# The causal mask of the score columns: a TensorE product with the identity, or an addition by VectorE in the PSUM bank

## The chip, the cores and the metric

The kernel runs on all 8 cores of one Trainium2 chip, one launch, no exchange between the cores. The metric is the device time of the slowest core in microseconds (us), as a median of a few executions. A profile is one execution, taken by the hardware profiler; its span goes from a core's first to its last instruction.

## The reference

One transformer block in parallel form: a layer norm without weights, attention with 16 query heads of 128 over one shared key and value head, and a gated feed-forward, both on the normalised input, added to the residual.

```python
xn = layernorm(x)                                  # (4, 2048, 2048)
q = (xn @ Wq).reshape(4, 2048, 16, 128); k = xn @ Wk; v = xn @ Wv
scores = einsum('bihd,bjd->bhij', q, k) / sqrt(128)
scores = where(j <= i, scores, -inf)               # causal
attn = softmax(scores) @ v @ Wo + bo
ffn = (silu(xn @ w_gate.T) * (xn @ w_up.T)) @ w_down.T      # hidden 8192
return x + attn + ffn
```

## The kernel before

Two cores share one batch element. Each takes every second row as its own (1024 rows, 8 tiles of 128 queries) and computes keys and values for all 2048. Keys are interleaved by pairs of tiles, so query tile tk (0 to 7) sees 256·(tk+1) keys, and only the last 256 of these need a mask: a 128x256 bf16 tile `mask_sb` of 0 and -1e30 that is the same for every query tile of a core.

The stream of work is written by hand. After a prologue (layer norm, transposes, keys and values, the first gate and up products) the program is a list of **slots**. A slot is 16 matmuls of 128x512 into one of four ring banks (`group`, L390: a gate, up or query product), and ahead of it TensorE does a **burst** (`burst`): one piece of attention. After each 16 slots of the feed-forward comes a back phase (L457), 128 matmuls that VectorE adds into `y_sb` (L672).

Attention is cut into 192 pieces ("subs"), one for each slot: a head, a query tile, and up to 1024 key columns; for tk of 4 and more a query tile has two pieces, c=0 with 1024 columns and c=1 with the rest. Two heads of the same tk follow each other, the first and the second head of a pair. For piece n:

- burst n, `scores`: the score matmuls (L406, one or two of up to 512 columns) into the two banks `score2`; if the piece is the last of its query tile, a further matmul (L409) of the identity with `mask_sb` accumulates onto the last 256 columns. The last matmul raises `p_s`. There is one `score2`, so `scores` first waits for `a_exp`, the exponential of piece n-1;
- VectorE, `row_max`: waits for `p_s`, takes the negated row maximum (L626, or for c=1 L629 and then the minimum with the first piece's, L631), raises `v_max`;
- ScalarE, `exps`: for c=1 a small exponential (L534), then exp over the whole piece with the row sum (L535), whose last instruction reads the accumulator and raises `a_exp`;
- VectorE, one slot later, `normalise`: scales the probabilities (L649 to L662);
- burst n+3: transposes of the probabilities (L420) into `turn`; VectorE copies them to `probsT` (L639); one burst later, after the second head of a pair, the products with v (L432).

VectorE's order within a slot is: `row_max` of this slot's piece, the copy of `turn`, the gate or up elementwise step of the group before (L614 or L618), `normalise` of the piece before. 128 of the 192 pieces are last of their query tile and have the mask: all pieces of tk 0 to 3 and the c=1 pieces of tk 4 to 7.

Of the kernel before, what the change touches and what calls it, by code (L numbers as in the profile page):

```python
# [137 lines left out]
def build_nc():  # L138
# [16 lines left out]
    with contextlib.ExitStack() as ctx:  # L155
        def sbuf(name, cols, dt):
            return ctx.enter_context(nc.sbuf_tensor(name, [128, cols], dt))

        def psum(name, cols, dt):
            return ctx.enter_context(nc.psum_tensor(name, [128, cols], dt))  # L160

        def sem(name):
            return ctx.enter_context(nc.semaphore(name))
# [3 lines left out]
        kT = sbuf("kT", 2048, BF16)  # L167
# [9 lines left out]
        id_sb = sbuf("id_sb", 128, BF16)  # L177
        mask_sb = sbuf("mask_sb", 256, BF16)
# [5 lines left out]
        score2 = psum("score2", 1024, F32)  # L184
# [15 lines left out]
        def qa(head, tk, n=128):  # L200
            at = head // 4 % 2 * 4096 + head % 4 * 1024 + tk * 128
            return qaT[:, at:at + n]
# [9 lines left out]
        def st(sub, col):  # L212
            at = sub.unit % N_STAT * 8 + col
            return stats[:, at:at + 1]
# [3 lines left out]
        def negm(sub):  # L218
            return st(sub, NEGM + sub.c)
# [30 lines left out]

        p_ring, v_ring, a_ring, a_tanh = sem("p_ring"), sem("v_ring"), sem("a_ring"), sem("a_tanh")

        p_s, v_raw, v_max, a_exp = sem("p_s"), sem("v_raw"), sem("v_max"), sem("a_exp")
        v_z, v_rec, v_f0, v_scale = sem("v_z"), sem("v_rec"), sem("v_f0"), sem("v_scale")
        p_pt, v_pt, p_av, a_av = sem("p_pt"), sem("v_pt"), sem("p_av"), sem("a_av")

# [85 lines left out]
        def tensor_program(E):  # L342
# [52 lines left out]
            def scores(sub):  # L395
                if sub.n:
                    E.wait_ge(a_exp, sub.n)
                else:
                    E.wait_ge(a_k, 16)
                    E.wait_ge(a_v, 16)  # L400
                if sub.tk % 4 == 0 and sub.c == 0:
                    E.wait_ge(a_ring, C.q_n[sub.head, sub.tk // 4])
                for lo in range(0, sub.cols, 512):
                    hi = min(lo + 512, sub.cols)
                    diagonal = sub.last and hi == sub.cols
                    mm = E.matmul(score2[:, lo:hi], qa(sub.head, sub.tk),  # L406
                                  kT[:, sub.key0 + lo: sub.key0 + hi], start=True, stop=not diagonal)
                    if diagonal:
                        mm = E.matmul(score2[:, hi - 256:hi], id_sb[:, :], mask_sb[:, :],  # L409
                                      start=False, stop=True)  # L410
                mm.then_inc(p_s, 1)

            def turn_probs(sub):
# [22 lines left out]
            def burst(j):  # L436
                if j in C.score_at:
                    scores(C.score_at[j])
                if j in C.turn_at:
                    turn_probs(C.turn_at[j])  # L440
                if j in C.av_at:
                    attend(C.av_at[j])
# [142 lines left out]
        def vector_program(E):  # L585
# [36 lines left out]

            def row_max(sub):
                E.wait_ge(p_s, sub.n + 1)
                if sub.c == 0:
                    E.reduce_max(negm(sub), score2[:, 0:sub.cols], axis=AX.X, negate=True).then_inc(v_max, 1)  # L626
                else:
                    raw[0] += 1
                    E.reduce_max(st(sub, NEGX), score2[:, 0:sub.cols], axis=AX.X, negate=True).then_inc(v_raw, 1)  # L629
                    E.wait_ge(v_raw, raw[0])  # L630
                    E.tensor_tensor(negm(sub), st(sub, NEGX), st(sub, NEGM), op=ALU.min).then_inc(v_max, 1)  # L631
# [66 lines left out]
            for kind, what in C.phases[2:]:  # L698
                if kind == "slots":
                    for i in range(len(what)):  # L700
                        if j in C.score_at:
                            row_max(C.score_at[j])
                        if j in C.turn_at:
                            pt_out(C.turn_at[j])
                        if i:
                            after_group(j - 1)
                            if j - 1 in C.unit_end_at:
                                normalise(C.unit_end_at[j - 1])
                        j += 1
                    after_group(j - 1)  # L710
                    if j - 1 in C.unit_end_at:
                        normalise(C.unit_end_at[j - 1])
                else:
                    back(kind, what)
# [81 lines left out]
```

## Time and profile before

| | |
|---|---|
| median of 3 executions | 1897.26 us |
| the profiled execution | 1896.66 us, span of its slowest core 1895.1 us |
| spans of the 8 cores | 1889.2 to 1895.1 us |
| TensorE (PE) busy | 1798.1 us, 95% |
| VectorE (DVE) busy | 1047.4 us, 55% |
| ScalarE (ACT) busy | 371.7 us, 20% |
| granted TensorE clock, mean | 0.987 on the slowest core |

The slots with attention run from 249 to 1480 us of the span. Of the page, the busy shares tell which engine is full; the chain that ended last tells which one the end hangs on; the groups by line give the duration of one instruction of each kind. In the timeline each row is an instruction or a merged run of them, with its start, its length, and the idle time of its engine before it with the releaser. A matmul's length there includes its pipeline, so what a matmul costs TensorE is read from one start to the next.

### The profile page before, as it was taken

What the parts mean: (1) busy time and instruction counts of PE and PEld (TensorE: products, weight loads), DVE (VectorE), ACT (ScalarE), POOL (GpSimd) and SP (SyncE); (2) the same over time, 40 slices, a digit from 0 to 9 for tenths busy, and PEclk for the clock granted to TensorE, in tenths of its full rate; (3) what the DMA queues carried; (4) which work ended last, traced back from release to release, by engine and by line L of the source; (5) the groups of instructions that cost most, each with busy time, mean ns of one, the idle gap of its engine ahead of it and who ended that gap; (6) DMA issues with size and microseconds to landing.
All of it is one profiled execution on the core that took longest, in us unless ns stands there. A gap on an engine that the chain in (4) does not pass through costs nothing.

```text
span 1895.1 us, 28205 instructions; the slowest of 8 cores (1889.2 to 1895.1 us)
## 1 busy us (share of the span) xinstructions
PE 1798.1 (95%) x9921; PEld 916.7 (48%) x10112; DVE 1047.4 (55%) x1920; ACT 371.7 (20%) x737; POOL 132.1 (7%) x194
## 2 busy tenths in 40 slices
PE   2865899999999999999999999999999999999998
PEld 2543345554555445545545455445555444444444
DVE  3442436655566674676675655676566444534425
ACT  2432022222322113311213132112222000000000
POOL 1006100000000000000000000000000000000000
PEclk9988899999999999999999999999999999999999
DMA  9460643433334315324443333324434344344334
GB/s 249 109 156 23 113 79 55 79 56 68 59 54 79 67 34 96 61 40 73 81 74 58 68 57 62 72 40 73 79 56 78 56 89 74 71 79 78 56 67 178
DMA packets 27782, 146.62 MB, mean 77 GB/s; under 512 B 3200, under 2 KB 3328, under 8 KB 21760
## 3 DMA queue, kind: packets, MB, share of 16 engines
q0 software_dynamic: 23760, 118.50, 35.9%
q1 hardware_dynamic: 3600, 26.22, 4.0%
q8 instruction: 87, 1.43, 0.3%
q14 instruction: 47, 0.39, 0.1%
q10 hardware_dynamic: 288, 0.10, 0.0%
HBM read 254.90 MB, written 8.39 MB: 139 GB/s over the span
## 4 chain that ended last, share of the span: by engine, by line
PE 92%; DMA 2%; POOL 2%; issue 1%; DVE 1%; ACT 1%; DVEq 0%; SPq 0%; ACTq 0%; POOLq 0%
PE ring L390 51%; PE ring L457 29%; PE turn L420 3%; PE score L406 3%; PE avps L432 3%; POOL y_sb L330 2%; DMA probsT<-x_oth 1%; DMA qaT<-wkv_l 1%; PE score L409 1%; PE score L371 1%; DVE ln_st L589 1%; DMA y_sb<-x_own 1%; PE score L377 1%; ACT probs L493 0%; PE turn L358 0%
## 5 line engine op out<-in xcount | busy, mean ns | idle before, releaser
L390 PE MATMUL ring<-xnT,gu_ring 128*128 128x512 bf16 x4469 | 1012.0, 379 | 7.2 <-DVE qaT L602 0.2
L390 PEld LDWEIGHTS ring<-xnT,gu_ring 128*128 128x128 bf16 x4608 | 445.1, 98 | 496.2 <-issue 0.5
L672 DVE TENSOR_TENSOR y_sb<-y_sb,ring 128x512 f32<-128x512 f32 x640 | 436.0, 687 | 130.0 <-PE ring L457 101.1
L457 PE MATMUL ring<-wd_sb,hact 128*128 128x512 bf16 x2012 | 445.5, 381 | 25.8 <-DVE y_sb L672 23.9
L457 PEld LDWEIGHTS ring<-wd_sb,hact 128*128 128x128 bf16 x2048 | 200.7, 98 | 267.6 <-issue 28.0
L535 ACT ACTIVATE probs<-score,stats 128x1024 bf16<-128x1024 f32 (+2 forms) x192 | 171.8, 895 | 640.3 <-DVE stats L626 639.4
L626 DVE TENSOR_REDUCE stats<-score 128x1 f32<-128x1024 f32 (+3 forms) x128 | 131.1, 1024 | 290.6 <-PE score L409 157.1
L516 ACT ACTIVATE gated<-ring 128x512 f32<-128x512 f32 x128 | 76.4, 597 | 511.2 <-PE ring L390 507.0
L618 DVE SCALAR_TENSOR_TENSOR hact<-gated,ring 128x512 bf16<-128x512 f32 x128 | 87.3, 682 | 128.9 <-PE ring L390 128.9
L614 DVE SCALAR_TENSOR_TENSOR gated<-gated,ring 128x512 f32<-128x512 f32 x128 | 87.1, 681 | 125.3 <-ACT gated L516 125.2
L457 PE MATMUL ring<-wd_sb,qaT 128*128 128x512 bf16 x502 | 110.6, 379 | 0.5
L639 DVE COPY probsT<-turn 128x1024 bf16<-128x1024 bf16 (+2 forms) x192 | 106.0, 552 | 8.8 <-PE turn L420 6.9
L420 PE MATMUL turn<-id_sb,probs 128*128 128x128 bf16 x1152 | 95.6, 219 | 0.0
L406 PE MATMUL score<-kT,qaT 128*128 128x512 bf16 (+1 forms) x314 | 92.3, 357 | 0.6
L420 PEld LDWEIGHTS turn<-id_sb,probs 128*128 128x128 bf16 x1152 | 79.4, 98 | 27.0 <-issue 2.8
L629 DVE TENSOR_REDUCE stats<-score 128x1 f32<-128x256 f32 (+3 forms) x64 | 52.8, 825 | 63.5 <-PE score L409 63.5
L457 PEld LDWEIGHTS ring<-wd_sb,qaT 128*128 128x128 bf16 x512 | 50.1, 98 | 60.4
L432 PE MATMUL avps<-probsT,v_sb 128*128 128x256 bf16 x576 | 73.3, 273 | 0.0
L289 POOL DMA_DIRECT2D gu_ring<-wu_l x64 | 34.0, 531 | 484.5 <-PE ring L390 484.5
L289 POOL DMA_DIRECT2D gu_ring<-wg_l x64 | 34.0, 531 | 445.5 <-PE ring L390 411.1
L432 PEld LDWEIGHTS avps<-probsT,v_sb 128*128 128x128 bf16 x576 | 53.7, 98 | 5.3
L406 PEld LDWEIGHTS score<-kT,qaT 128*128 128x128 bf16 x320 | 31.2, 98 | 37.9 <-issue 0.3
(51 smaller groups left out, 582.0 us busy)
## 6 DMA issues: line engine op xcount, KB each, us to landing
gu_ring<-wg_l POOLq DMA_DIRECT2D x64, 512.0 KB, 5.1
gu_ring<-wu_l POOLq DMA_DIRECT2D x64, 512.0 KB, 5.1
wd_sb<-wd_l POOLq DMA_DIRECT2D x16, 2048.0 KB, 15.1
y_sb<-x_own SPq DMA_DIRECT2D x8, 1024.0 KB, 21.5
probsT<-x_oth SPq DMA_DIRECT2D x8, 1024.0 KB, 7.5
gu_ring<-wq_l POOLq DMA_DIRECT2D x16, 512.0 KB, 5.1
wd_sb<-wo_l POOLq DMA_DIRECT2D x4, 2048.0 KB, 15.7
y<-y_sb SPq DMA_DIRECT2D x8, 1024.0 KB, 3.9
```

Source lines behind the costliest of these rows:

```text
L390: mm = E.matmul(out, w[:, dc * 128:(dc + 1) * 128], xnT[:, dc * 1024 + th * 512: dc * 1024 + (th + 1) * 512], start=(dc == 0), stop=(dc == ...
L406: mm = E.matmul(score2[:, lo:hi], qa(sub.head, sub.tk), kT[:, sub.key0 + lo: sub.key0 + hi], start=True, stop=not diagonal)
L420: mm = E.transpose(turn[:, q8 * 128:(q8 + 1) * 128], prob(sub)[:, q8 * 128:(q8 + 1) * 128], id_sb[:, :])
L432: mm = E.matmul(avps[:, 0:256], v_sb[:, jt * 128:(jt + 1) * 128], pair_T(pair)[:, jt, :, :], start=(jt == 0), stop=(jt == n - 1))
L457: mm = E.matmul(out, lhs, wd_sb[:, i * 2048 + es * 512: i * 2048 + (es + 1) * 512], start=(i == 0), stop=(i == 3))
L516: E.activation(gated[:, (n - 1) % 2 * 512:((n - 1) % 2 + 1) * 512], ring[k % N_RING], AF.Tanh, scale=0.5).then_inc(a_tanh, 1)
L535: E.activation(prob(sub), score2[:, 0:sub.cols], AF.Exp, bias=negm(sub), accum_out=zsum(sub)).then_inc(a_exp, 1)
L614: E.scalar_tensor_tensor(buf, buf, 1.0, ring[k % N_RING], ALU.add, ALU.mult).then_inc(v_ring, 1)
L618: E.scalar_tensor_tensor(hact[:, hq * 1024 + th * 512: hq * 1024 + (th + 1) * 512], buf, 0.5, ring[k % N_RING], ALU.mult, ALU.mult).then_i ...
L626: E.reduce_max(negm(sub), score2[:, 0:sub.cols], axis=AX.X, negate=True).then_inc(v_max, 1)
L639: E.tensor_copy(pair_T(sub.pair)[:, j0:j0 + n, sub.hh, :], turn[:, 0:sub.cols].rearrange("p (jt q) -> p jt q", q=128)).then_inc(v_pt, 1)
L672: E.tensor_add(ysl, ysl, ring[k % N_RING]).then_inc(v_ring, 1)
```

## The change

The matmul L409 is gone. In `row_max` VectorE first adds `mask_sb` to the last 256 score columns in the bank, in place, waits for that addition (a new semaphore `v_mask`), and then takes the row maximum as before. `p_s` is now raised by the last score matmul itself, which closes its own accumulation.

```diff
                 for lo in range(0, sub.cols, 512):
                     hi = min(lo + 512, sub.cols)
-                    diagonal = sub.last and hi == sub.cols
                     mm = E.matmul(score2[:, lo:hi], qa(sub.head, sub.tk),
-                                  kT[:, sub.key0 + lo: sub.key0 + hi], start=True, stop=not diagonal)
-                    if diagonal:
-                        mm = E.matmul(score2[:, hi - 256:hi], id_sb[:, :], mask_sb[:, :],
-                                      start=False, stop=True)
+                                  kT[:, sub.key0 + lo: sub.key0 + hi], start=True, stop=True)
                 mm.then_inc(p_s, 1)
...
             def row_max(sub):
                 E.wait_ge(p_s, sub.n + 1)
+                if sub.last:
+                    diagonal = score2[:, sub.cols - 256:sub.cols]
+                    E.tensor_add(diagonal, diagonal, mask_sb[:, :]).then_inc(v_mask, 1)
+                    E.wait_ge(v_mask, sub.unit + 1)
                 if sub.c == 0:
```

No other instruction changes its place. On TensorE, in the bursts of tk=1 and tk=2 of a pair of heads (score, then transposes `turn`, then the products `avps`, then the slot's group `ring`), before:

```order
188 L390 MATMUL ring<-xnT,gu_ring 128x512 x16
189 L406 MATMUL score<-kT,qaT 128x512
190 L409 MATMUL score<-mask_sb,id_sb 128x256
191 L420 MATMUL turn<-id_sb,probs 128x128 x2
192 L432 MATMUL avps<-probsT,v_sb 128x256 x16
```

and of the change, at the same place:

```order
169 L391 MATMUL ring<-xnT,gu_ring 128x512 x16
170 L406 MATMUL score<-kT,qaT 128x512
171 L417 MATMUL turn<-id_sb,probs 128x128 x2
172 L429 MATMUL avps<-probsT,v_sb 128x256 x16
```

The row between score and transposes is gone, and nothing else moved. On VectorE, two slots of the change, the c=1 piece of tk=7, first head (with the wait of each instruction), and the unmasked c=0 piece after it:

```order
240 L624 TENSOR_TENSOR score<-score,mask_sb 128x256 [waits p_s]
241 L630 TENSOR_REDUCE stats<-score 128x1 [waits v_mask]
242 L632 TENSOR_TENSOR stats<-stats 128x1 [waits v_raw]
243 L640 COPY probsT<-turn 128x8x128 [waits p_pt,p_av]
244 L611 SCALAR_TENSOR_TENSOR gated<-gated,ring 128x512 [waits a_tanh]
245 L627 TENSOR_REDUCE stats<-score 128x1 [waits p_s]
246 L640 COPY probsT<-turn 128x6x128 [waits p_pt,p_av]
```

The addition stands ahead of the masked piece's maximum and takes over its wait for `p_s`; everything that VectorE does later in the slot is behind it.

## Rows read from the trace of the kernel before

**Rows 1.** The page: span, busy time of TensorE, chain by engine.

```profile
span 1895.1 us, 28205 instructions; the slowest of 8 cores (1889.2 to 1895.1 us)
...
PE 1798.1 (95%) x9921; PEld 916.7 (48%) x10112; DVE 1047.4 (55%) x1920; ACT 371.7 (20%) x737; POOL 132.1 (7%) x194
...
PE 92%; DMA 2%; POOL 2%; issue 1%; DVE 1%; ACT 1%; DVEq 0%; SPq 0%; ACTq 0%; POOLq 0%
```

**Rows 2.** Waits: who waited for whom, us in total, times, longest.

```profile
ACT probs L535 <- DVE stats L626: 639.4, 122, 32.3
...
PEld score L406 <- issue: 0.3, 1, 0.3
```

**Rows 3.** Groups by form: count, busy us, mean ns, idle before.

```profile
L672 DVE TENSOR_TENSOR y_sb<-y_sb,ring 128x512 f32<-128x512 f32 x640 | 436.0, 687 | 130.0 <-PE ring L457 101.1 <-POOL y_sb L330 27.4
L626 DVE TENSOR_REDUCE stats<-score 128x1 f32<-128x1024 f32 x80 | 97.9, 1224 | 162.0 <-PE score L406 133.5 <-PE score L409 28.5
...
L409 PE MATMUL score<-mask_sb,id_sb 128*128 128x256 bf16 x128 | 34.9, 273 | 0.0
...
L626 DVE TENSOR_REDUCE stats<-score 128x1 f32<-128x256 f32 x16 | 6.8, 424 | 53.4 <-PE score L409 53.4
```

**Rows 4.** Timeline, 801 to 812 us: a masked c=1 piece of tk=7, first head.

```profile
801.86 0.21 DVE L649 SCALAR_TENSOR_TENSOR stats<-stats 128x1 f32<-128x1 f32 x1
...
802.17 0.16 DVE L652 RECIPROCAL stats<-stats 128x1 f32<-128x1 f32 x1
...
803.18 0.59 PE L406 MATMUL score<-kT,qaT 128*128 128x512 bf16 x2
...
803.61 0.27 PE L409 MATMUL score<-mask_sb,id_sb 128*128 128x256 bf16 x1
...
803.72 0.61 PE L420 MATMUL turn<-id_sb,probs 128*128 128x128 bf16 x8
803.99 1.23 DVE L629 TENSOR_REDUCE stats<-score 128x1 f32<-128x1024 f32 x1 [0.66 <-PE score L409]
...
806.10 0.68 DVE L614 SCALAR_TENSOR_TENSOR gated<-gated,ring 128x512 f32<-128x512 f32 x1
806.83 0.19 ACT L535 ACTIVATION_READ_ACCUMULATOR probs<-score,stats 128x1 f32 x1
...
807.62 0.59 PE L406 MATMUL score<-kT,qaT 128*128 128x512 bf16 x2
...
808.05 0.50 PE L420 MATMUL turn<-id_sb,probs 128*128 128x128 bf16 x6
...
808.32 1.23 DVE L626 TENSOR_REDUCE stats<-score 128x1 f32<-128x1024 f32 x1 [1.54 <-PE score L406]
...
811.84 0.59 PE L406 MATMUL score<-kT,qaT 128*128 128x512 bf16 x2
```

**Rows 5.** Timeline, 994 to 999 us: the same slot, VectorE 0.46 us late.

```profile
994.44 0.59 PE L406 MATMUL score<-kT,qaT 128*128 128x512 bf16 x2
...
998.58 0.19 ACT L535 ACTIVATION_READ_ACCUMULATOR probs<-score,stats 128x1 f32 x1
...
998.91 0.59 PE L406 MATMUL score<-kT,qaT 128*128 128x512 bf16 x2
```

**Rows 6.** Timeline, 411 to 413 us: after the piece of tk=3, first head.

```profile
411.85 0.19 ACT L535 ACTIVATION_READ_ACCUMULATOR probs<-score,stats 128x1 f32 x1
...
412.87 0.59 PE L406 MATMUL score<-kT,qaT 128*128 128x512 bf16 x2
```

**Rows 7.** Timeline, 787 to 790 us: after the c=1 piece of tk=6, first head.

```profile
787.93 0.19 ACT L535 ACTIVATION_READ_ACCUMULATOR probs<-score,stats 128x1 f32 x1
...
789.21 0.59 PE L406 MATMUL score<-kT,qaT 128*128 128x512 bf16 x2
```

**Rows 8.** Timeline, 402 to 405 us: after the piece of tk=2, first head.

```profile
402.94 0.19 ACT L535 ACTIVATION_READ_ACCUMULATOR probs<-score,stats 128x1 f32 x1
...
404.32 0.49 PE L406 MATMUL score<-kT,qaT 128*128 128x512 bf16 x2
```

More of the change, by code:

```diff
@@ L251, in build_nc @@
         p_ring, v_ring, a_ring, a_tanh = sem("p_ring"), sem("v_ring"), sem("a_ring"), sem("a_tanh")
-        p_s, v_raw, v_max, a_exp = sem("p_s"), sem("v_raw"), sem("v_max"), sem("a_exp")
+        p_s, v_mask, v_raw, v_max = sem("p_s"), sem("v_mask"), sem("v_raw"), sem("v_max")
+        a_exp = sem("a_exp")
         v_z, v_rec, v_f0, v_scale = sem("v_z"), sem("v_rec"), sem("v_f0"), sem("v_scale")
```

## The prediction

> **What bounds the kernel now.** I read the page first: TensorE is busy 95% of the span, and the chain that ended last is 92% TensorE [rows 1]. So TensorE's own instructions set the time, as long as nothing it waits for comes late. Next the waits: ScalarE waits long for VectorE's row maxima, and that costs nothing; what the reader is to look for is a row in which TensorE waits for a piece of attention. In 192 pieces there is one of 0.3 us [rows 2]. So in the attention slots TensorE is never held up by more than a trace. Then the timeline of single slots, for two things: what a masked slot costs TensorE more than another, and how much time is left between the end of a piece's exponential and the moment at which TensorE wants to overwrite the score banks. The change takes from the first and spends from the second.
>
> **What it removes.** One matmul of 256 columns in each of 128 masked pieces [rows 3]. Its cost is not its 273 ns, which include the pipeline, but from its start to that of the next: 803.61 to 803.72, 0.11 us [rows 4]. The check is the slot length. From the first score matmul of the masked slot to that of the next slot it is 807.62 - 803.18 = 4.44 us with 8 transposes; the unmasked slot after it takes 811.84 - 807.62 = 4.22 us with 6 [rows 4]. The difference of 0.22 is two transposes and the mask product. Eight transposes take 0.445 us: in the masked slot two score matmuls take 803.61 - 803.18 = 0.43 and the group of 16 at the same rate 16 x 0.215 = 3.45, which with 0.11 leaves 4.44 - 0.43 - 0.11 - 3.45 = 0.45, or 0.056 each. So the mask product is 0.22 - 0.11 = 0.11; taking half of a 512-column matmul (0.215), 0.107. The sum is 128 x 0.107 = **13.7 us less on TensorE**. The transposes' first weights loaded under the mask product; in the unmasked slot they follow the second score matmul directly, 808.05 after 807.62, at the same 0.43 as the mask product did (803.61 after 803.18) [rows 4]. So no gap is left where it stood.
>
> **What it adds.** On VectorE one addition of 128x256, f32 in and out of the bank with a bf16 mask, and a wait before the maximum. No row of before has it. The nearest is the addition L672 with 512 columns, 687 ns. For the slope the maximum: (1224 - 424) / 768 = 1.04 ns a column [rows 3]. So the addition with 256 columns is 687 - 256 x 1.04 = **0.42 us**. Bounds: below, the columns alone, 0.27; above, as long as the addition of 512, 0.69 (should writing into the bank be dear). The wait: after L649, which ends at 802.07, L652 starts at 802.17 [rows 4], a dependent pair of this engine like the one to come, so **0.10 us**. The delay of the maximum, and so of the exponential, is 0.42 + 0.10 = 0.52 us (from 0.37 to 0.79). It counts from `p_s`, which comes 0.107 us earlier with the rest of the burst, as the next slot's start does too, so that this part cancels.
>
> A rule says otherwise of the wait. VectorE: DVE Perf Modes, section "The DRAIN you can't avoid", in the Trainium skill, has it that a semaphore after each operation costs nothing extra over the flush between operations. By that the delay would be only the addition, 0.42 us, and the sum below would lose its stall. The row decides for me, 0.10 us.
>
> **How much time there is.** In the tightest slot the exponential ends at 806.83 + 0.19 = 807.02 and the next score matmul starts at 807.62 [rows 4]. How close can these come? One slot of the same kind shows it, in which VectorE was late: end at 998.77, next score at 998.91, that is 0.14 us, and this slot lasted 4.47 us for 4.44 [rows 5]. So the slack is 807.62 - 807.02 - 0.14 = 0.46 us for the c=1 piece of tk=7, first head. Likewise 412.87 - 412.04 - 0.14 = 0.69 us for tk=3, first head [rows 6]; 789.21 - 788.12 - 0.14 = 0.95 for c=1 of tk=6, first head [rows 7]; 404.32 - 403.13 - 0.14 = 1.05 for tk=2, first head [rows 8]. Each of the four comes 8 times; the second head of a pair is followed by a burst with the products with v ahead of its group, or by a back phase, and has more; the rest are smaller pieces. So a delay of 0.52 exceeds the slack only in the first kind, by 0.06: 8 x 0.06 = **0.5 us of stalls**.
>
> **What else is behind the addition.** On VectorE the copy of `turn`, the gate step and `normalise` of the piece before move back by 0.5 us. `turn` is wanted in the next burst: the copy ends no later than about 0.1 us after the gate step starts (806.10), now near 806.7, and the transposes start at 808.05 [rows 4]. The ring bank that the gate step frees is wanted four groups later, and the scaled probabilities two bursts later. VectorE is free again before the next maximum, since it idles 0.66 us before the one and 1.54 us before the other [rows 4]; the delay in the masked slot is taken out of the 1.54. So these cost nothing; if that cover were gone, the price would be the same 0.5 us once more in each such slot. DMA is untouched: the queues carry the same transfers, asked for at most 14 us earlier over the whole span.
>
> **The sum.** The profiled execution took 1896.66 us. 1896.66 - 13.7 + 0.5 = 1883.5 us. The median of before, 1897.26, is 0.6 us above its profiled execution; with that it is 1884.1, and I say **1884**.
>
> **The rivals.**
> - *All hidden.* The delay stays under 0.46 us (an addition near its lower bound, or no cost for the wait): 1897.3 - 13.7 = 1883.6. For it: the slack that is missing is only 0.06. Hardly to be told from the forecast.
> - *A dear addition.* 0.69 us, as the addition of 512 columns. Then the delay is 0.79 and the stalls are 8 x (0.79 - 0.46) + 8 x (0.79 - 0.69) = 3.4 us: 1897.3 - 13.7 + 3.4 = 1887. For it: no row shows VectorE writing into a score bank. Against: the length follows the columns, in the maxima at least [rows 3].
> - *The round trip becomes the bound, and the kernel is slower than before.* In the four kinds above TensorE waits for the exponential in each slot. The stalls are 8 x (4 d - 3.15) for a delay d above 1.05 us, and they eat the 13.7 us when d = 1.22, an addition with its wait at 2.3 times what I take. At d = 1.5 it would be 22.8 us from these alone, some 1907 us and more. Against: no VectorE row of that width is near it, 0.42 us for 256 columns of maximum [rows 3].
> - *The change doesn't free TensorE.* Where the mask product only filled time in which the transposes' weights had to load, its going gives a gap instead: 1897 us, within 1 us. Against: the unmasked slot, which has no such gap [rows 4].
>
> **How the numbers follow.** The forecast 0.70, all hidden 0.10, a dear addition 0.12, the round trip 0.03, no freeing 0.05. The range holds the first three, and on both sides some 4 us for the spread of medians: 1879 to 1892. A change of 2% here is 38 us, about what a measurement of this kernel surely tells from none. Faster by that would need three times what TensorE is rid of: 0.01. Slower by 38 us needs 52 us of stalls, 0.4 us in each of the 128 masked pieces: 0.02. Within 2%: 0.97.
>
> **What would show it.** In the profile after: TensorE's busy time lower by about 14 us and no line for the mask product; the addition near 0.42 us x128 with the maximum 0.10 us behind it; ScalarE's exponential in the tk=7 slot ending near 0.42 us later against the burst's start; rows in which TensorE waits before the scores, at most some tenths of a us each and about 8 of them; masked slots that last 0.107 us less than before (tk=7, first head: 4.33 to 4.39 us for 4.44). It would be wrong if the addition took 0.7 us or more, if the group matmuls waited for ring banks, or if the granted clock in the slots fell.

## The result and the profile after

The change takes 1888.66 us (median of 5 executions) for 1897.26 us before: ratio 0.9953, 95% interval 0.9939 to 0.9968. That is 8.6 us less, where the sum had 13.2. Run again beside other kernels it gave 1888.15 us for 1897.32, ratio 0.9951 (0.9938 to 0.9965). In some executions of every kernel one half of the chip shows a lower granted clock and takes longer (2223.72 us in one of the change's); the measured times here and below are medians of the others.

The profiled execution of the change took 1888.87 us. Its page, the rows that answer to [rows 1], and the waits that answer to [rows 2] (who waited for whom: us in total, times, longest):

```profile
span 1887.3 us, 28396 instructions; the slowest of 8 cores (1881.3 to 1887.3 us)
...
PE 1797.7 (95%) x9984; PEld 902.1 (48%) x9984; DVE 1101.8 (58%) x2048; ACT 371.0 (20%) x737; POOL 132.2 (7%) x194
...
PE 92%; DMA 2%; POOL 2%; DVE 1%; issue 1%; ACT 1%; DVEq 0%; ACTq 0%; SPq 0%; POOLq 0%
```

```profile
PEld turn L417 <- issue: 17.1, 51, 0.9
...
PEld score L406 <- issue: 4.4, 16, 0.5
PE turn L417 <- DVE probs L659: 1.1, 3, 0.4
```

TensorE's busy time hardly fell on this core, 1798.1 to 1797.7, because the trace of before lacks some matmul records there (L390 x4469 of 4608) and that of the change has all. On core 1, where both are complete, it fell from 1806.7 to 1796.4. The weight loads are complete in both, and fell by the 128 that are gone (10112 to 9984). The waits are the news. Weight loads ahead of scores came late 16 times, which was forecast in kind. Weight loads ahead of the transposes came late 51 times, 17.1 us in total, which was not. The before trace has the same row with 2.8 us, 15 times:

```profile
PEld turn L420 <- issue: 2.8, 15, 0.3
```

The releaser reads "issue" and the engine PEld, so this isn't found by looking for TensorE behind VectorE. The idle time of the weight loads isn't a loss one to one either, since they run ahead of the matmuls; what is lost is read from the matmuls' starts, below.

The addition itself (by form; count, busy us, mean ns, idle before):

```profile
L624 DVE TENSOR_TENSOR score<-score,mask_sb 128x256 f32<-128x256 f32 x128 | 55.4, 433 | 176.7 <-PE score L406 176.6
```

433 ns, for the 0.42 us taken from [rows 3].

Where in the span did the time go? The rows of the score matmuls give the start of the first and of the last one. On core 2, before and after:

```profile
L406 PE MATMUL score<-kT,qaT x314: 272/379/379, 249.3 to 1466.7; 128*128 128x512 bf16 x125, 128*128 128x256 bf16 x32
```

```profile
L406 PE MATMUL score<-kT,qaT x320: 272/379/379, 251.3 to 1459.0; 128*128 128x512 bf16 x144, 128*128 128x256 bf16 x16
```

So the attention slots took 1466.7 - 249.3 = 1217.4 us before and 1459.0 - 251.3 = 1207.7 after, 9.7 us less, and 9.9 less as a mean over the 8 cores (1217.4 and 1207.55; no core is further than 0.15 from it). The tail behind them is equal within 0.1 us (428.4 and 428.3). The start is not: the slowest core's first score came at 249.3 us before and at 251.3 after. This length, attention slots, is the ruler for all that follows, as a mean over the cores: single cores lie within 0.2 us of it, and in the change's two profiles the mean is the same to 0.1 us, where the total carries the start with it.

**The slot in which the saving vanished.** Timeline of before, the c=1 piece of tk=4, second head (its scores have one matmul of 256 columns), and the transposes of the burst:

```profile
594.08 0.48 DVE L658 TENSOR_SCALAR probs<-probs,stats 128x1024 bf16<-128x1024 bf16 x1
594.31 0.10 PEld L406 LDWEIGHTS score<-kT,qaT 128*128 128x128 bf16 x1
594.52 0.27 PE L406 MATMUL score<-kT,qaT 128*128 128x256 bf16 x1
594.52 0.10 PEld L409 LDWEIGHTS score<-mask_sb,id_sb 128*128 128x128 bf16 x1
594.63 0.27 PE L409 MATMUL score<-mask_sb,id_sb 128*128 128x256 bf16 x1
594.79 0.46 PEld L420 LDWEIGHTS turn<-id_sb,probs 128*128 128x128 bf16 x8 [0.17 <-issue]
594.82 0.61 PE L420 MATMUL turn<-id_sb,probs 128*128 128x128 bf16 x8
```

The same slot of the change:

```profile
593.05 0.48 DVE L659 TENSOR_SCALAR probs<-probs,stats 128x1024 bf16<-128x1024 bf16 x1
593.27 0.10 PEld L406 LDWEIGHTS score<-kT,qaT 128*128 128x128 bf16 x1
593.48 0.27 PE L406 MATMUL score<-kT,qaT 128*128 128x256 bf16 x1
593.75 0.46 PEld L417 LDWEIGHTS turn<-id_sb,probs 128*128 128x128 bf16 x8 [0.39 <-issue]
593.78 0.61 PE L417 MATMUL turn<-id_sb,probs 128*128 128x128 bf16 x8
593.86 0.43 DVE L624 TENSOR_TENSOR score<-score,mask_sb 128x256 f32<-128x256 f32 x1 [0.34 <-PE score L406]
...
594.40 0.42 DVE L630 TENSOR_REDUCE stats<-score 128x1 f32<-128x256 f32 x1
```

From the score matmul to the transposes it is 0.30 us in both (594.82 - 594.52 and 593.78 - 593.48). What sets it is VectorE's scaling of these very probabilities: it ends at 594.56 and at 593.53, and the transposes start 0.26 and 0.25 us later. In before the mask product ran inside this wait and cost nothing; without it 0.19 us of the 0.30 are idle. VectorE was not late through the addition here: the piece before, whose slot holds the scaling, is a c=0 piece and has no mask.

### The profile page after: what moved, and what is told of

Same layout as the page of the kernel before. It is cut to its first block, busy times and chain, and to the rows that moved or that the text cites. A ratio compares the mean times of both kernels' runs of the same rounds, so it can differ in the third digit from the quotient of the medians.

```text
span 1887.3 us, 28396 instructions; the slowest of 8 cores (1881.3 to 1887.3 us)
## 1 busy us (share of the span) xinstructions
PE 1797.7 (95%) x9984; PEld 902.1 (48%) x9984; DVE 1101.8 (58%) x2048; ACT 371.0 (20%) x737; POOL 132.2 (7%) x194
## 4 chain that ended last, share of the span: by engine, by line
PE 92%; DMA 2%; POOL 2%; DVE 1%; issue 1%; ACT 1%; DVEq 0%; ACTq 0%; SPq 0%; POOLq 0%
PE ring L391 51%; PE ring L454 29%; PE turn L417 4%; PE avps L429 3%; PE score L406 3%; POOL y_sb L331 2%; DMA probsT<-x_oth 1%; DMA qaT<-wkv_l 1%; PE score L372 1%; DVE ln_st L586 1%; DMA y_sb<-x_own 1%; PE score L378 1%; ACT probs L490 0%; PE turn L359 0%; PE avps L359 0%
## 5 line engine op out<-in xcount | busy, mean ns | idle before, releaser
L391 PE MATMUL ring<-xnT,gu_ring 128*128 128x512 bf16 x4608 | 1029.8, 379 | 0.0
L611 DVE SCALAR_TENSOR_TENSOR gated<-gated,ring 128x512 f32<-128x512 f32 x128 | 87.2, 681 | 125.1 <-ACT gated L513 125.1
L624 DVE TENSOR_TENSOR score<-score,mask_sb 128x256 f32<-128x256 f32 x128 | 55.4, 433 | 176.7 <-PE score L406 176.6
L417 PEld LDWEIGHTS turn<-id_sb,probs 128*128 128x128 bf16 x1152 | 77.3, 97 | 45.9 <-issue 17.1
```

The source lines that it names most:

```text
L391: mm = E.matmul(out, w[:, dc * 128:(dc + 1) * 128], xnT[:, dc * 1024 + th * 512: dc * 1024 + (th + 1) * 512], start=(dc == 0), stop=(dc == ...
L417: mm = E.transpose(turn[:, q8 * 128:(q8 + 1) * 128], prob(sub)[:, q8 * 128:(q8 + 1) * 128], id_sb[:, :])
L611: E.scalar_tensor_tensor(buf, buf, 1.0, ring[k % N_RING], ALU.add, ALU.mult).then_inc(v_ring, 1)
```

## The experiments

Three hypotheses stood against each other for the missing 4.6 us. A: the round trip through the addition. B: the transposes' wait for scaled probabilities. C: the start of the span. Each run was also compared on the ruler, the attention slots. For a table by slot I took, on core 2, the time from each burst's first weight load to the next burst's, subtracted that of before, and added the 0.107 us that a masked slot should save; summed by kind of slot this is what each kind lost (us, 7 or 8 slots of a kind; the tk=7 row is the masked slot with the one behind it, since a late weight load moves time from one to the other; the kinds left out make up at most 0.3 in all, but for the last column, whose others the text tells):

```
kind of slot                    change   neither  attend first  scale first  twice
tk=0 second head                  0.78    -0.03        0.83        -0.02      2.80
tk=4 second head, c=1             0.99     0.66       -0.45        -0.48      0.66
tk=5 second head, c=1             0.97     0.44       -0.02         0.00      0.41
tk=6 second head, c=1             0.46     0.51       -0.01        -0.02      0.94
tk=7 second head, c=1             0.27     0.26        0.00        -0.03      0.25
tk=7 first head, c=1, and next    0.59     0.23        0.60         0.61      4.90
```

**Neither product nor addition.** The addition taken out of the change:

```diff
                 E.wait_ge(p_s, sub.n + 1)
-                if sub.last:
-                    diagonal = score2[:, sub.cols - 256:sub.cols]
-                    E.tensor_add(diagonal, diagonal, mask_sb[:, :]).then_inc(v_mask, 1)
-                    E.wait_ge(v_mask, sub.unit + 1)
```

> The change without its addition: no mask product on TensorE and no addition on VectorE. The mask is left out of the computation; nothing else is. Before took 1897.5 us, the change 1888.7. Theory A (round trip): what the change lacks of the 13.7 us is the addition's delay of the exponential. Then it is gone here and the full 13.7 come out: 1883.8 us. Theory B (scaling): the mask product had covered a wait of the transposes for the scaled probabilities (v_scale), which VectorE finishes late in the slot before, with or without an addition; its going lays this wait bare in the second head's c=1 bursts of tk 4 to 6, worth about 2.4 us. Then this takes about 1886 us, and TensorE still waits before transposes there. Theory C (prologue): the loss lies ahead of the attention slots and is a matter of the execution: then this comes to 1883.8 as well, with some execution-to-execution spread.

Measured: 1885.10 us, ratio 0.9946 (0.9929 to 0.9962); attention slots 1205.8 us, 11.6 less than before. The transposes still wait:

```profile
PEld turn L417 <- issue: 14.6, 44, 0.5
...
PEld score L406 <- issue: 0.3, 1, 0.3
```

So the removal alone brings 11.6 and not 13.7, and 1207.55 - 1205.8 leaves 1.75 us for the addition. A as the whole cause falls, and so does C, which gave the same 1883.8; B's part is there without any addition, 0.66 + 0.44 + 0.51 + 0.26 = 1.9 us. The waits ahead of the scores went with the addition (16 to 1).

**The addition alone.** The mask product put back into the change:

```diff
+                    diagonal = sub.last and hi == sub.cols
                     mm = E.matmul(score2[:, lo:hi], qa(sub.head, sub.tk),
-                                  kT[:, sub.key0 + lo: sub.key0 + hi], start=True, stop=True)
+                                  kT[:, sub.key0 + lo: sub.key0 + hi], start=True, stop=not diagonal)
+                    if diagonal:
+                        mm = E.matmul(score2[:, hi - 256:hi], id_sb[:, :], mask_sb[:, :],
+                                      start=False, stop=True)
```

> The addition alone: the mask product stays on TensorE and VectorE adds the mask as well (a masked score is then -2e30 instead of -1e30). Both theories: the addition costs the round trip in the c=1 piece of tk=7, first head, 8 x 0.07 us by the change's trace, with the product in place: 1898.1 us, 0.6 above before. Theory A, if the addition is what costs the missing 4 to 5 us: 1902 us. Theory B: no more than 1898.5, as the product still covers the transposes' wait.

Measured: 1898.68 us, ratio 1.0009 (1.0000 to 1.0018); attention slots 1218.95 us, 1.5 more than before. On core 2 its 1.6 us are 0.6 of round trip in the tk=7 slots and three single slots with 0.3 to 0.4 us each, in which VectorE itself paused (last section). This is above my 0.6, by those three. The four kernels with and without the two parts, in attention slots: before 1217.4; addition alone +1.5; removal alone -11.6; both -9.9. The parts nearly add.

**The products with v ahead of the transposes.** In the burst:

```diff
-                if j in C.turn_at:
-                    turn_probs(C.turn_at[j])
                 if j in C.av_at:
                     attend(C.av_at[j])
+                if j in C.turn_at:
+                    turn_probs(C.turn_at[j])
```

> The change with one step moved: in a burst that has both, the products with v (attend) are issued ahead of the transposes instead of behind them. They need nothing that the slot's VectorE work makes, and they take 0.9 to 1.6 us, more than the wait for the scaled probabilities. Theory B: the waits before transposes in the second head's c=1 bursts are gone, 0.99 + 0.97 + 0.46 + 0.27 = 2.7 us less: 1886.0 us; what is left are the waits in the second head of tk=0, which have no products with v (0.8 us), and the round trip (0.6 us). Theory A: no change, 1888.7 us.

Measured: 1883.70 us, ratio 0.9929 (0.9916 to 0.9943); attention slots 1204.5 us, 3.1 less than the change (2.7 forecast). The same slot as above:

```profile
591.70 0.48 DVE L659 TENSOR_SCALAR probs<-probs,stats 128x1024 bf16<-128x1024 bf16 x1
...
592.13 0.27 PE L406 MATMUL score<-kT,qaT 128*128 128x256 bf16 x1
592.14 0.86 PEld L429 LDWEIGHTS avps<-probsT,v_sb 128*128 128x128 bf16 x8
592.24 1.04 PE L429 MATMUL avps<-probsT,v_sb 128*128 128x256 bf16 x8
...
593.12 0.61 PE L417 MATMUL turn<-id_sb,probs 128*128 128x128 bf16 x8
```

The products with v start 0.11 us after the score matmul, and when the transposes' turn comes at 593.12 the scaling has been done since 592.18. In the tk=4 slots 0.45 us more than the mask product came out, which is the wait that before had already. The total is 5.0 us below the change's 1888.66 and 4.4 below its second measurement; what exceeds 3.1 is for the most part the start of the span, below.

**The addition twice.**

```diff
                     E.tensor_add(diagonal, diagonal, mask_sb[:, :]).then_inc(v_mask, 1)
-                    E.wait_ge(v_mask, sub.unit + 1)
+                    E.wait_ge(v_mask, 2 * sub.unit + 1)
+                    E.tensor_add(diagonal, diagonal, mask_sb[:, :]).then_inc(v_mask, 1)
+                    E.wait_ge(v_mask, 2 * sub.unit + 2)
```

> The change with the addition and its wait done twice on VectorE (a masked score becomes -2e30). The delay of a masked piece's exponential is 1.06 us instead of 0.53. By the slacks of before (0.46, 0.69, 0.95, 1.05 us, 8 times each) the round trip then stalls TensorE 8 x (0.60 + 0.37 + 0.11 + 0.01) = 8.7 us instead of 0.6: 1896.8 us. Theory B adds to this: in the second head of tk=0 the slot before is a masked one, and its scaling comes 0.53 us later still, where the wait is already at its edge: up to 8 x 0.53 = 4 us more, 1900 us or somewhat above. Slacks that are wrong would show as another sum: if the round trip had no part in it, 1889 to 1893 us.

Measured: 1898.44 us, ratio 1.0007 (0.9997 to 1.0017); attention slots 1219.1 us, 11.5 more than the change. The tk=7 kind lost 4.90 us, 0.61 in each of 8 slots, for 0.60 forecast from the slack of 0.46 [rows 4]; tk=3 lost 0.4 each for 0.37 [rows 6]; tk=2 0.01 each, as forecast [rows 8]; tk=6 0.14 each in six slots, for 0.11 [rows 7], and more in two with a pause of VectorE. The second head of tk=0 went from 0.78 to 2.80, half of the 4 us that theory B allowed at most. So the slacks were measured right, the round trip costs what they say, and it is 0.6 us with one addition. The waits, slowest core:

```profile
PEld score L406 <- issue: 20.7, 36, 1.0
PEld turn L417 <- issue: 18.9, 49, 1.0
PE score L406 <- ACT probs L532: 6.1, 18, 0.6
```

**The scaling ahead of the gate step.** On VectorE, from the change:

```diff
                         if i:
-                            after_group(j - 1)
                             if j - 1 in C.unit_end_at:
                                 normalise(C.unit_end_at[j - 1])
+                            after_group(j - 1)
```

> The change with VectorE's scaling of the probabilities (normalise) ahead of the gate or up step of the same slot instead of behind it, so that it ends 0.6 us earlier in the slot; TensorE's order is the change's. Theory B: every wait of the transposes goes, in the second head's c=1 bursts (2.7 us in the change's trace, and about 0.4 us that before has too) and in the second head of tk=0 (0.8 us): 3.9 us less than the change, and 0.8 us less than with the products with v issued first (1884.2): 1883.4 us. Only the round trip's 0.6 us is left. Theory A: 1888.7 us. Against it: the ring bank of the gate step is freed up to 1.7 us later; should that bind, TensorE would wait before group matmuls and the time stays at 1885 or above.

Measured: 1883.63 us (of 1882.84, 1883.63 and 1883.73), ratio 0.9927 (0.9911 to 0.9942); attention slots 1203.6 us on every core, 3.95 less than the change for 3.9 forecast. No row of waits ahead of the attention's transposes is left; what remains is the row ahead of the scores, that of the round trip:

```profile
PEld score L406 <- issue: 4.6, 17, 0.5
```

and the slot:

```profile
585.50 0.48 DVE L659 TENSOR_SCALAR probs<-probs,stats 128x1024 bf16<-128x1024 bf16 x1
585.89 0.68 DVE L611 SCALAR_TENSOR_TENSOR gated<-gated,ring 128x512 f32<-128x512 f32 x1
586.32 0.10 PEld L406 LDWEIGHTS score<-kT,qaT 128*128 128x128 bf16 x1
586.53 0.27 PE L406 MATMUL score<-kT,qaT 128*128 128x256 bf16 x1
586.54 0.54 PEld L417 LDWEIGHTS turn<-id_sb,probs 128*128 128x128 bf16 x8
586.64 0.61 PE L417 MATMUL turn<-id_sb,probs 128*128 128x128 bf16 x8
```

From score to transposes 0.11 us instead of 0.30: the whole 0.107, and the 0.08 that before lost here as well. No ring bank was missed for the later gate step.

**Both moves.** The last diff and that of the products with v, together.

> Both moves together, the products with v ahead of the transposes and the scaling ahead of the gate step. Theory B: they remove the same waits, so they don't add: 1883.4 us, as the scaling first alone. If each removed something of its own, 1880 us.

Measured: 1883.69 us, ratio 0.9927 (0.9915 to 0.9940); attention slots 1203.6 us. They remove the same waits and don't add.

**Before, with the products with v first.** The diff of the products with v, made in the kernel before; nothing else.

> The kernel before, mask product and all, with the products with v issued ahead of the transposes: the control for the move. Theory B: the mask product covers the wait nearly whole, so the move has 0.4 to 1 us to give here: 1896.7 us, against 4.5 us in the change. If the move is good by itself, whatever the mask does: 1893 us.

Measured: 1896.83 us, ratio 0.9997 (0.9987 to 1.0007); attention slots 1217.0 us, 0.45 less than before. The move by itself is worth nothing that a total shows; it is worth 3.1 us once the mask product is gone.

**The change again.**

> The change once more, unaltered, beside the others on one chip. Its attention slots were 9.9 us shorter than before's (mean of the 8 cores of the two profiles), its total 8.7 to 8.8 us; the first score matmul of its slowest core came 2.0 us later. If that lies in the execution (theory C), this gives 1887.6 us, and a profile whose start is not late; if it is the kernel's own, 1888.7 us again.

Measured: 1888.15 us, ratio 0.9951 (0.9938 to 0.9965); attention slots 1207.6 us, the same as in its first profile to 0.1. The first score of its slowest core came at 250.9 us, 251.3 in the first profile, while in the profiles of before and the other seven kernels it came at 249.1 to 250.7. Of the total's shortfall against the ruler, 9.9 - 8.6 = 1.3 us, 0.7 is left (9.9 - 9.2), between the two readings of theory C. The start can be worked out for the executions without a trace too, as the slowest core's span less the ruler and the tail. The means are 249.7 (18 executions) and 250.0 us (12) for before, 251.0 (5) and 250.6 (4) for the change, and 249.4 to 249.9 for the other seven kernels. So it is the start that took 1.3 us from the change's gain the first time and 0.6 the second. Why it came late with this kernel, and not with the others that share its prologue, stays open.

## Why the prediction was right in sign and range, and wrong in size

- **TensorE sets the time, each instruction off it counts.** Held. All of the gain lies in the attention slots.
- **The mask product costs 0.107 us in each of 128 slots.** The price was right; that it is paid in every slot was not. The step that failed stands under "What it removes": "So no gap is left where it stood". I took it from one unmasked slot, with two 512-column scores ahead of its transposes [rows 4], and used it for every kind. At tk=4, second head, there is one score of 256 columns, the transposes come up 0.3 us sooner, and the product stood inside a wait. A row for it was in the trace of before, 15 waits of the transposes' weight loads, 2.8 us. [rows 2] shows the like row for the scores (one wait, 0.3 us) and leaves this one out, so "In 192 pieces there is one of 0.3 us" was a false reading.
- **What else is behind the addition.** "the scaled probabilities two bursts later" was the false term. It holds for one-piece tiles. The c=0 piece of a two-piece tile is scaled only together with its c=1 piece, two slots after its own (the "one slot later" in the description of the kernel holds for a tile's last piece), and its transposes follow in the next burst, about 0.25 us behind the scaling's end. In the second head of tk=0 this meets the addition: there the slot before is a masked one, and the scaling comes later by the addition as well. Mis-sized was thus the term of stalls ahead of transposes: nothing in the sum, 3.5 us by slots (0.78 + 0.99 + 0.97 + 0.46 + 0.27). Of these 1.9 come with the removal alone. Another 1.2 stand in three slots, at 296, 521 and 935 us, behind a pause of VectorE that the added instructions moved there (last section), and 0.4 are the addition's own delay in the second head of tk=0. So of the 1.75 us that the addition cost, its length explains less than half.
- **The addition: 0.42 us and 0.10 us for the wait.** Measured 0.433, and 0.11 from its end to the maximum's start (593.86 + 0.43 to 594.40 above). The rule that a semaphore costs nothing over the flush (VectorE: DVE Perf Modes, "The DRAIN you can't avoid", in the Trainium skill) does not describe this trace: a dependent operation starts 0.10 to 0.11 us after the end of the one before, an independent one, L611 behind L659 in the slot above, at 585.89 where L659 ends at 585.98.
- **The round trip: 8 x 0.06 us.** Held, and confirmed by doubling the addition. In the tightest slot the exponential ends at 804.76 and the next score starts at 804.90, the 0.14 us of [rows 5]; the slot lasted 804.90 - 800.49 = 4.41 us, a little over the 4.33 to 4.39 forecast:

```profile
800.49 0.59 PE L406 MATMUL score<-kT,qaT 128*128 128x512 bf16 x2
...
804.57 0.19 ACT L532 ACTIVATION_READ_ACCUMULATOR probs<-score,stats 128x1 f32 x1
804.87 0.13 PEld L406 LDWEIGHTS score<-kT,qaT 128*128 128x128 bf16 x2 [0.38 <-issue]
804.90 0.59 PE L406 MATMUL score<-kT,qaT 128*128 128x512 bf16 x2
```

- **The rivals.** A dear addition gave 1887 us, near the measured time, and is not what happened: the addition has its forecast length. The round trip as bound fell with the slacks. "The change doesn't free TensorE" was true in part, in some 30 slots of 128 on core 2, and by another way than I gave it: not the transposes' weights but their data came late.
- **The signs of being wrong.** None showed: the addition took 0.433 us, the group matmuls' weight loads have one wait of 0.3 us in the whole trace, and the granted clock is 0.987 on the slowest core as before. The mechanism failed without any of them, by a wait that they did not name.
- **The sum by its terms.** Attention slots: 13.2 us forecast (13.7 - 0.5), 9.9 measured; the difference is the transposes' waits. The total lost another 0.6 to 1.3 us at the start of the span, which no step spoke of and whose cause no run settled. The measured 1888.7 lies above all three cases that the range was made for (1884, 1884, 1887); what kept it inside was the 4 us added for the spread of medians, not a step that foresaw it.

## What to carry to other kernels

An instruction on the engine that sets the time may stand inside a wait for something that it doesn't use itself; taking it out then brings nothing there, and the time must be read from the instruction behind it, slot kind by slot kind, not from one slot. Weight loads that come late show such waits while the matmuls still look dense. Where the removed instruction had covered a late input, moving the producer forward (here the scaling ahead of a step that nobody waited for) gives the saving back: 14 us less than before instead of 9, with two lines swapped.

## What the runs showed of the hardware

VectorE pauses for about 0.35 us at fixed places of its program. Between two dependent operations 0.1 us apart elsewhere, a few rows have 0.45 us, and they stand at the same instructions on all 8 cores of the change and again in its second profile. The kernel whose VectorE program is the same (the products with v first) has nearly all of them too; the first:

```profile
295.58 0.16 DVE L655 TENSOR_TENSOR stats<-stats 128x1 f32<-128x1 f32 x1 [0.45 <-DVE stats L653]
...
296.59 0.61 PE L417 MATMUL turn<-id_sb,probs 128*128 128x128 bf16 x8 [0.38 <-DVE probs L659]
```

```profile
295.02 0.16 DVE L655 TENSOR_TENSOR stats<-stats 128x1 f32<-128x1 f32 x1 [0.46 <-DVE stats L653]
```

Two more of them, each with the transposes that waited behind it:

```profile
521.09 0.49 DVE L657 TENSOR_SCALAR probs<-probs,stats 128x1024 bf16<-128x1024 bf16 x1 [0.23 <-issue]
...
522.23 0.61 PE L417 MATMUL turn<-id_sb,probs 128*128 128x128 bf16 x8 [0.28 <-DVE probs L659]
...
934.79 0.16 DVE L655 TENSOR_TENSOR stats<-stats 128x1 f32<-128x1 f32 x1 [0.46 <-DVE stats L653]
...
936.02 0.61 PE L417 MATMUL turn<-id_sb,probs 128*128 128x128 bf16 x8 [0.43 <-DVE probs L659]
```

Before has them at other instructions, one of them is [rows 5]. Three of these pauses account for 1.0 of the 1.6 us that the addition alone cost on core 2: adding instructions moved the pauses to where TensorE was waiting. They keep to a count: taking all of VectorE's records in the change's trace in order, its waits included, the three that cost TensorE time are records 443, 1083 and 2235, 5 x 128 and 9 x 128 apart, and most of the others are multiples of 128 from these. In before [rows 5] is record 2235 as well, another instruction there. Not each 128th record shows a pause. What makes them was not tried.
